# Reordering VectorE, TensorE, ScalarE and load queues around a soft-mixture stage and the state-space stage behind it

## The edit

In the mixture's expert loop VectorE does the step sizes behind the next expert's maxima and the state offset, and at the last expert the running maximum (`tops`) ahead of the copies of the transposed exponentials. Behind the last combine, the three residual operations of pair 5 are spread between the other operations, the turned sums are kept later, and `state_rows` loses one wait. TensorE's first projection is done in three parts, behind three different jobs, and no longer at one place. In the state-space stage the loads for tile 1 are issued ahead of the first load of activations, and ScalarE rounds tile 2 at the start of step 0, ahead of the evacuation of tile 1's projection.

```diff
--- before.py
+++ after.py
@@ -1223,7 +1223,6 @@
                 dve.wait_ge(s["u_pow"], n + 1)
                 if b and q == PAIRS - 1:
                     dve.wait_ge(s["u_x"], n - 3)
-                    dve.wait_ge(s["u_un"], n - 1)
                 elif n >= 2:
                     dve.wait_ge(s["u_x"], n - 1)
                 for k in range(2):
@@ -1359,16 +1358,16 @@
                     dve.wait_ge(s["small_in"], 64)
                     nc.vector.tensor_tensor(ubdt, ubdt, ubdt2, ALU.add).then_inc(s["u_bias"], 1)
                 for et in range(E):
-                    if b and 2 <= et < E - 1:
-                        step_sizes(0, et - 2)
                     if et + 1 < E:
                         maxima(b, et + 1)
                     if b and et:
                         state_offset(0, et - 1)
+                    if b and 2 <= et < E - 1:
+                        step_sizes(0, et - 2)
+                    if et == E - 1:
+                        tops(b, et)
                     for g in range(2, NG):
                         copy_t(b, ("exp", et, g))
-                    if et == E - 1:
-                        tops(b, et)
                     scale_slots(b, et)
                     if et:
                         copy_t(b, ("slots", et - 1, 0))
@@ -1444,12 +1443,15 @@
                 if ahead:
                     turned_low(b + 1, NG - 1)
             step_sizes(1, PAIRS - 4)
-            keep_turned(1)
+            residual(PAIRS - 3, 0)
             state_rows(1, PAIRS - 1)
             step_sizes(1, PAIRS - 3)
+            residual(PAIRS - 3, 1)
             state_offset(1, PAIRS - 1)
+            keep_turned(1)
+            residual(PAIRS - 3, 2)
             step_sizes(1, PAIRS - 2)
-            for q in range(PAIRS - 3, PAIRS):
+            for q in range(PAIRS - 2, PAIRS):
                 for i in range(3):
                     residual(q, i)
             step_sizes(1, PAIRS - 1)
@@ -1838,11 +1840,12 @@
             for kind, q in tail:
                 if kind == "u":
                     state_turn(1, q)
-                    if q == PAIRS - 3:
-                        for bank_of in range(3):
-                            first_projection(bank_of)
+                    if q < PAIRS - 1:
+                        first_projection(q - PAIRS + 3)
                 else:
                     state_steps(1, q)
+                    if q == PAIRS - 2:
+                        first_projection(2)
 
 
 def least(v):
@@ -1973,8 +1976,8 @@
                 sp.dma_start(m.rows.rearrange("(t p) c -> p t c", p=P)[:, tile(r), :],
                              hx[:, r % HB]).then_inc(m.rows_late if late_row else rows_out[r % HB], 16)
 
+            stage(1)
             inputs(0)
-            stage(1)
             inputs(2)
             sp.dma_start(gw[:], w["gate_wT"].rearrange("(h p) n -> p h n", p=P)).then_inc(s["gate_in"], 16)
             for dst, src in ((m.wg, w["Ws_gT"]), (m.wu, w["Ws_uT"]), (m.wd, w["Ws_dT"])):
@@ -2140,7 +2143,7 @@
             decay(0)
             late_exp()
             for n in range(LAST):
-                if n and is_job(n + 2):
+                if is_job(n + 2):
                     high(n + 2)
                 if is_job(n - 5):
                     scores(n - 5)
@@ -2152,8 +2155,6 @@
                     y_high(n - 1)
                 if is_job(n + 1):
                     by_state(n + 1)
-                if n == 0:
-                    high(2)
                 if n == 2:
                     late_sums()
                 if is_job(n + 1):
```

## The computation

```python
logits = jnp.einsum('bsd,etd->bset', xn, se)
dispatch = jax.nn.softmax(logits, axis=1)
slots = jnp.einsum('bsd,bset->betd', xn, dispatch)
h = jax.nn.gelu(slots @ w1, approximate=False)
processed = h @ w2
combine = jax.nn.softmax(logits.reshape(b, s, e * t), axis=-1)
out = jnp.einsum('bnd,bsn->bsd', processed.reshape(b, e * t, d), combine)
...
zxbcdt = u @ W_in + b_in                    # u: the rows, normalised twice
dt = softplus(zxbcdt[..., 2 * INNER + 2 * STATE:] + dt_bias)
h = exp(dt * A) * h + (dt * xs) outer B     # step by step over 2048 tokens
y = (h . C + D_skip * xs) * silu(z)
x = x + ga * (input_tensor + y @ W_out + b_out)
```

## Baseline

| | |
|---|---|
| median of 3 runs | 1735.35 us (1732.59 to 1735.53) |
| profiled execution | 1735.53 us, span 1733.8 us |
| mean granted TensorE clock | 0.985 |
| TensorE busy | 1637.8 us, 94% |
| VectorE busy | 1208.5 us, 70% |
| ScalarE busy | 732.7 us, 42% |
| GpSimd busy | 541.5 us, 31% |

### Profiler output for the unedited kernel

How to read it: one execution, slowest core, us unless ns; L and a number is a source line. 1 busy time by engine, 2 the same in 40 slices (tenths; PEclk the granted TensorE clock), 3 DMA queues, 4 the chain that set the end, 5 groups by cost and what they waited for, 6 DMA issues and landing times. The chain is left out here.

```text
span 1733.8 us, 25488 instructions
## 1 busy us (share of the span) xinstructions
PE 1637.8 (94%) x9248; PEld 1378.4 (80%) x9248; DVE 1208.5 (70%) x2665; ACT 732.7 (42%) x1443; POOL 541.5 (31%) x443
## 2 busy tenths in 40 slices
PE   6999989989999999999988999999989999999996
PEld 4688878888876888867876888888768788989895
DVE  5777677764544556656797899999967945666663
ACT  3333333434323434435436666666521324454442
POOL 2100020000000002332344666566400023777764
PEclk9999999999999999999999999999989999999998
DMA  6000000010010000031115222222241124666553
GB/s 225 4 1 1 1 1 1 1 43 7 0 49 0 1 13 13 19 107 55 33 50 203 65 76 76 78 82 83 62 153 55 49 64 142 154 146 162 136 123 37
DMA packets 80248, 111.55 MB, mean 64 GB/s; under 512 B 15982, under 2 KB 60154, under 8 KB 79868
## 3 DMA queue, kind: packets, MB, share of 16 engines
q1 hardware_dynamic: 66172, 91.43, 16.5%
q0 software_dynamic: 12288, 17.31, 5.6%
q10 hardware_dynamic: 1664, 1.18, 0.2%
HBM read 81.59 MB, written 27.68 MB: 63 GB/s over the span
## 5 line engine op out<-in xcount | busy, mean ns | idle before, releaser
L2994 POOL DMA_INDIRECT out<-k_eo,idx x64 | 117.2, 1832 | 75.5 <-DVE k_eo L3086 60.8
L1883 POOL DMA_INDIRECT k_xe<-rows_dram,idx x64 | 82.4, 1288 | 179.5 <-DVE idx L2927 141.2
L1716 PE MATMUL d_pO<-d_sp,d_raw 128*128 128x257 f32 x512 | 116.1, 384 | 1.9 <-DVE x L1197 1.7
L1716 PEld LDWEIGHTS d_pO<-d_sp,d_raw 128*128 128x128 f32 x512 | 96.9, 192 | 16.6 <-DVE x L1197 2.4
L537 ACT ACTIVATE b_p<-b_pS,b_nmax 128x2048 f32<-128x2048 f32 (+14 forms) x32 | 40.6, 1270 | 139.8 <-DVE b_nmax L678 139.8
L61 PE MATMUL b_pO<-b_vh,b_ph 128*128 128x256 f32 x302 | 87.9, 291 | 4.4 <-DVE b_pl L660 4.3
L62 PE MATMUL b_pO<-b_vh,b_pl 128*128 128x256 f32 x302 | 85.6, 283 | 0.0
L63 PE MATMUL b_pO<-b_vl,b_ph 128*128 128x256 f32 x302 | 85.6, 283 | 0.0
L333 POOL TENSOR_TENSOR x<-x,b_vrow 128x256 f32<-128x256 f32 x32 | 24.0, 780 | 186.4 <-DVE b_hs L606 186.3
L2076 ACT ACTIVATE g_dlm<-d_cumb,mod 128x128 f32<-128x128 f32 x256 | 78.5, 395 | 3.6 <-DMA d_cumb<-cum_dram 3.6
L3045 ACT ACTIVATE k_act_g<-k_pg 128x512 f32<-128x512 f32 x64 | 38.3, 598 | 88.6 <-PE k_pu L63 88.6
(11 more groups left out here) (555 smaller groups left out, 5270.3 us busy)
## 6 DMA issues: line engine op xcount, KB each, us to landing
d_cumb<-cum_dram SPq DMA_DIRECT2D x32, 512.0 KB, 4.2
k_wf<-in_WgT SPq DMA_DIRECT2D x16, 512.0 KB, 3.9
k_wf<-in_WuT SPq DMA_DIRECT2D x16, 512.0 KB, 4.9
k_wf<-in_WdT SPq DMA_DIRECT2D x16, 512.0 KB, 6.8
rows_dram<-h_hx SPq DMA_DIRECT2D x32, 136.0 KB, 3.8
x<-in_x SPq DMA_DIRECT2D x8, 512.0 KB, 10.5
d_w<-in_w SPq DMA_DIRECT2D x4, 1024.0 KB, 6.2
uT_dram<-d_ug SPq DMA_DIRECT2D x16, 256.0 KB, 2.4
```

Source lines behind the costliest of these rows:

```text
L1716: last = nc.tensor.matmul(pO[:, t % 2, 0:PW], raw[e][:, t * P:(t + 1) * P], proc[e], start=e == 0, stop=e == E - 1)
L1883: nc.gpsimd.indirect_dma_start(out=m.xe[:, e % 2, t, :], out_offset=None, in_=m.rows, in_offset=bass.IndirectOffsetOnAxis(ap=column(m, e, ...
L2994: nc.gpsimd.indirect_dma_start(out=out, out_offset=bass.IndirectOffsetOnAxis(ap=column(m, e, t), axis=0), in_=eo[:, e % 2, t, :], in_offse ...
```

## On the chip

Change in run time: +1.2%.

The changed kernel takes 1754.46 us (median of 4 runs, 1750.91 to 1756.29) against 1733.97 us (median of 4, 1732.45 to 1735.53) for the kernel before: 20.5 us more, a ratio of 1.0115 with a 95% interval of 1.0096 to 1.0136. The profiled execution of the changed kernel took 1757.82 us, at a span of 1756.1 us, so the trace is a little longer than the median.

A forecast was written before the change was run, and what follows sets the result against it. TensorE, 94% busy, was taken to bound the kernel, so a reorder pays only where it waits. Terms -1.0 -1.7 +1.2 = -1.5 us led from 1735.35 to 1733.9 us, range 1730.0 to 1736.8 us.

The forecast's parts named there:

- The step that failed: Second batch's expert loop: step-size addition behind the maxima lets ScalarE's exponentials start earlier; about 1 us gained, running maximum included.
- The running maximum: Last expert of the mixture: maximum moved ahead of the copies, counted within the same gain of about 1 us.
- The residual spread: End of the mixture: three of nine VectorE residual operations, 2.1 us, move into earlier waits; 1.7 us gained.
- The projection split: End of the mixture: first projection split around the turns fills TensorE's gaps without shortening the last pair's chain; no term.
- The start of the state stage: Activations load goes behind tile 1's loads, early rounding delays the evacuation to about 922 us; TensorE loses about 1.2 us.

## Looking back

### Why the prediction was wrong

The forecast was a change within the noise, 1733.9 us with 1730.0 to 1736.8 us as its range. Measured were 1754.46 us, 20.5 us above the 1733.97 us of the kernel before.

**The main cause** is the step-size addition of the second batch's expert loop, put behind the next expert's maxima. Besides computing, this small VectorE operation empties a half of the buffer through which TensorE's transpositions go. Put behind 2.8 us of VectorE work, it makes TensorE wait 2.4 us in each of five experts, 11.9 us in all, and after most of these waits TensorE works for a time at its 1.2 GHz level: eight slot matmuls take 3.02 us in place of 1.89. With this addition alone moved in the kernel before, the kernel takes 1748.06 in place of 1733.54 us, 14.5 us more (ratio 1.0092, interval 1.0066 to 1.0118), and the expert loops grow from 355.0 to 372.0 us. An expert's pass takes 16.14 us in the kernel before, and with the addition moved 18.23 us where the clock stays up and 19.92 us where it falls, in four of five: of the 17.0 us some 10 are waiting and some 7 the clock. Put back alone in the changed kernel, it takes the time from 1754.46 to 1738.58 us. Behind only one reduction of 0.6 us it costs nothing (1734.02 against 1733.54 us).

**The step that failed** was the statement that moving the addition lets the exponentials start earlier and, with the maximum, saves about 1 us. They start later: 10.6 us behind the start of an expert's pass, where they started 9.5 us behind it. ScalarE's wait for the maxima did go from 7.2 to 0.2 us, but because ScalarE comes to it later, held 2.45 us by the transpositions that TensorE could not write. The prediction itself had noted that TensorE did not pass the wait for the maxima on, so nothing was to be had even from an earlier start; and it never asked who waits for the operation that was moved back. The kernel before shows no row for it, since the addition came in time. It is read from the code: transposition n waits for the copy out of job n - 2, and two jobs ahead of the second group of exponentials stands the step-size job.

**The running maximum** was put in the same 1 us of gain. It costs 4 to 5 us: moved alone, 1738.76 against 1733.54 us (ratio 1.0025, interval 1.0010 to 1.0039), and 3.9 us in the trace. At the last expert of the second batch VectorE is late already, and TensorE waited 1.3 us for its copies; a 2.3 us operation ahead of them makes that 3.5 us, and the sixteen matmuls behind it take 5.41 in place of 3.72 us. The prediction gave no wait that this move was to shorten, and did not look at this one. With the step-size addition put back in the changed kernel, 5.0 us remain, about what the maximum costs alone.

**The residual spread** was to end the mixture 1.7 us earlier. With the spread, the dropped wait, the load order and the early rounding alone, the end is 18.1 us long against 18.2 us. VectorE's last operation comes only about 0.6 us earlier against the last combine matmul, and it no longer sets the end. The next stage starts 4.4 us behind the issue of the last store in every kernel with the spread or the split. Against that mark the size of the term was sound: had the store stayed where it was, the stage would have started at 906.43 + 4.4 = 910.8 us in place of 912.5, an estimate from these times. But the last store is issued 12.9 in place of 11.4 us after the last combine, and so 1.5 of the 1.7 us are lost. In that chain two GpSimd powers take 1.23 and 1.16 us in place of 0.70 and 0.69, while VectorE's residual operations now run beside them; that they are what delays the store was not tried alone.

**The projection split** was said to fill TensorE's gaps and not to shorten the chain through the last pair, and no term of the sum allowed for a longer chain. In the trace it is longer: split alone, the stretch grows from 18.2 to 21.2 us, since the block of three parts had covered a wait of 1.6 us for VectorE, and the third part now stands ahead of the last turn at the lower clock. In the whole time of that kernel no loss is measured (ratio 0.9993, interval 0.9975 to 1.0010), so its share of the 20.5 us is not settled.

**The start of the state stage** was to lose 1.2 us. The mechanism holds: ScalarE waits 4.51 us for the activations and TensorE 3.23 us behind it, more than forecast. But the stage as a whole takes 325.4 us against 325.7. With the load order and the early rounding but without the moves in the expert loop and the split, TensorE has this one wait, 3.0 us, in the first 48 us of the stage; the kernel before has four others there, 2.6 us together. So the new wait stands in place of old ones, and next to nothing is lost.

The Trainium skill has a case akin to the main cause in "TensorE: Matmul & The Clock Gate", section "A second HAM failure mode: psum-queue depth-cycling": in a bf16 kernel that goes through PSUM banks in turn, TensorE idles briefly between groups of matmuls so often that its clock swings between the two levels, and throughput is lost by that. The trace agrees in kind: with the addition moved alone, the granted clock is 0.91 in four of the five windows of 20 us from 660 to 760 us and 1.00 in the other, where the kernel before has 1.00 throughout that loop.

### What to carry to other kernels

Before an operation is moved back, ask what it frees, not only what it computes: a short read of a shared buffer can be the one thing that a later job of the busiest engine waits for, and where it comes in time the trace has no row that says so. Follow the buffer's rotation in the code, and measure the room: here 0.6 us of delay was free and 2.8 us cost 3.4 us a pass. A wait of another engine that the busiest one does not pass on was worth nothing here, and that it vanished from the list did not mean that its engine worked earlier: compare start times within a pass, not only waits.

### What the runs showed of the hardware

A wait of 2.38 us was enough for TensorE's clock to fall to 1.2 GHz behind most of the waits and not behind all: at 714.95 us eight matmuls took 3.09 us behind it, at 734.86 us 1.89 us behind an equal one.

GpSimd's power of two numbers for each partition took 0.70 us beside an idle VectorE or its small operations, 1.23 us beside a VectorE addition and 1.16 us beside a multiplication of two 128x512 operands from SBUF, and 1.62 us beside a subtraction of 128x1024 elements (at 861.47 us of the kernel before). The Trainium skill says in "SBUF — State Buffer", section "Who interferes with whom", that a VectorE instruction with two SBUF inputs contends with a GpSimd instruction that reads SBUF; these durations agree with that.

The stage behind the state stage, whose code is the same everywhere, took from 200.2 to 203.6 us in the eight traces, with granted clocks from 0.89 to 0.97 in the 60 us around its start. Differences of 3 us in a whole execution of this kernel therefore need the stretch to be read, not only the total.
